# Attention stacks: interleaved rows, two load rounds, own semaphores for the main rows

### What does this kernel compute?

```python
def _mha(q, k, v, wq, wk, wv, wo):
    B, S, d = q.shape
    dh = d // H
    qh = (q @ wq).reshape(B, S, H, dh)
    kh = (k @ wk).reshape(B, S, H, dh)
    vh = (v @ wv).reshape(B, S, H, dh)
    scores = jnp.einsum('bqhd,bkhd->bhqk', qh, kh) / jnp.sqrt(jnp.asarray(dh, q.dtype))
    attn = jax.nn.softmax(scores, axis=-1)
    ctx = jnp.einsum('bhqk,bkhd->bqhd', attn, vh).reshape(B, S, d)
    return ctx @ wo
...
for c in range(NUM_NOD):
    ...
    q = ew[c, 0] * (nodes[in_q] @ We[eq] + be[eq])
    k = ew[c, 1] * (nodes[in_k] @ We[ek] + be[ek])
    v = ew[c, 2] * (nodes[in_v] @ We[ev] + be[ev])
    o = _mha(q, k, v, Wq[c], Wk[c], Wv[c], Wo[c])
    nodes[c] = act_w[c] * o + q
...
x = x + _L0_attn_a_ref(_layernorm(x, axis=-1), ...)
x = x + _L0_ffn_ref(_layernorm(x, axis=-1), ...)
x = x + _L0_attn_b_ref(_layernorm(x, axis=-1), ...)
x = x + _L0_ffn_ref(_layernorm(x, axis=-1), ...)
```

### Which lines change?

- Rows: in both stacks the 16 rows of one part stand 4 partitions apart (main) or 2 apart (rest) where they stood side by side; q and k have the same order.
- Semaphores: the 8 main moves of q and of k each count on q_main and k_main, the 4 rest moves on q_stacked and k_stacked. The rounds wait for the main ones, the first score of a unit for the rest.
- Opening: SyncE's loads wait for no memset. The rows of ones are no longer set by VectorE and GpSimd in place; one small tile is set and copied by 4 DMAs. VectorE makes parts 0 and 1 of k, then of q (with rspread as the second scratch), and both parts 2 last; k's main moves start after k's part 1 on SyncE's queue, q's main moves after q's part 1 on ScalarE's.
- The rounds ahead are cut in 44 and 8; the first maxima are turned in between.
- In "first", v has its own load and semaphore, and the loads of q and k are issued a unit earlier; GpSimd splits k ahead of the second maxima.

The diff, cut to its core (new semaphores and the tile ones are left out):

```diff
 K_PART = (0, 1, 0, 1, 2, 0)
-PART_ROW = (0, 16, 32, 48, 0, 16)
+PART_ROW = (0, 1, 2, 3, 0, 1)
+PART_STEP = (4, 4, 4, 4, 2, 2)
 SHIFT_ROW = 32
...
 LEAD = 13
+FIRST_MAX = 44
 RING = 16
...
-    constants = 4 if ffn else 3
-    constants1 = 3 if ffn else 2
+    constants = 3 if ffn else 2
+    constants1 = 1 if ffn else 0
     with ExitStack() as ctx:
...
         A_BANK, B_BANK, PV_BANK = 0, 3, 7
-        load_count = 64 if ffn else 80
+        load_count = 64
...
             if a == 0 and b == 1:
-                pe.wait_ge(s.q_stacked, cnt(ua, 192, 192))
-                pe.wait_ge(s.k_stacked, cnt(ua, 192, 192))
+                pe.wait_ge(s.q_main, cnt(ua, 128, 128))
+                pe.wait_ge(s.k_main, cnt(ua, 128, 128))
             rows = slice(64 * b, 64 * b + KMAIN)
...
             pe.wait_ge(s.b_taken, probs_out)
+            if step == 0 and not ffn:
+                pe.wait_ge(s.v_loaded, cnt(u, 16, 16))
             if kb == 0:
...
                     wait(pe, s.b_taken, rb.count_before(u, kind, key))
+                    if step == 0 and i == 0:
+                        pe.wait_ge(s.q_stacked, cnt(u, 64, 64))
+                        pe.wait_ge(s.k_stacked, cnt(u, 64, 64))
                     if kb == 0 and i == 0:
...
                 pe_turned(b_banks(("v", 0)), xv, w1[:, WF_V:WF_V + P]).then_inc(s.b_filled, 1)
-            for key in ra.ahead:
+            for key in ra.ahead[:FIRST_MAX]:
                 wait(pe, s.a_taken, ra.count_ahead(key) - 3)
...
             pe.wait_ge(s.const, constants)
-            pe.wait_ge(s.const1, constants1)
+            wait(pe, s.const1, constants1)
+            pe.wait_ge(s.ones_moved, 64)
             wait(pe, s.b_taken, rb.count_ahead(("max", 0)) - 2)
             pe_turn_max(pe, b_banks(("max", 0)), 0, 0).then_inc(s.b_filled, 1)
+            for key in ra.ahead[FIRST_MAX:]:
+                wait(pe, s.a_taken, ra.count_ahead(key) - 3)
+                pe_round(pe, 0, 0, key)
             pe_unit(pe, 0, 0, "first")
...
+        def stack_row(eng, p, parts, stack, part_of, j, b, stacked):
+            row, at, step = 64 * b + PART_ROW[j], 4 * (b if j < 4 else 1 - b), PART_STEP[j]
+            eng.dma_start(stack[p][row:row + step * (DH - 1) + 1:step, at:at + 4, :], parts[64 * b:64 * b + 64, part_of[j], :]
+                          ).then_inc(stacked, 16)
+        def stack_main(eng, p, parts, stack, part_of, stacked, halves=(0, 1)):
+            for j in range(4):
+                for b in halves:
+                    stack_row(eng, p, parts, stack, part_of, j, b, stacked)
+        def stack_rest(eng, p, parts, stack, part_of, stacked):
+            for j in range(4, PARTS):
+                for b in range(2):
+                    stack_row(eng, p, parts, stack, part_of, j, b, stacked)
         @block.scalar
...
                 act_v(act, ("v", 0), 0, rb.count_ahead(("v", 0)), 3)
+            act.wait_ge(s.step, 6)
+            stack_main(act, 0, q_parts, qs, Q_PART, s.q_main, halves=(1, 0))
             act.wait_ge(s.b_filled, rb.count_ahead(("max", 0)))
...
+        def split_first(dve, src, tmp, parts, made, steps):
+            dve.wait_ge(*made)
+            nc.vector.tensor_copy(parts[0], src).then_inc(s.step, 1)
+            dve.wait_ge(s.step, steps + 1)
+            nc.vector.tensor_tensor(tmp, src, parts[0], ALU.subtract).then_inc(s.step, 1)
+            dve.wait_ge(s.step, steps + 2)
+            nc.vector.tensor_copy(parts[1], tmp).then_inc(s.step, 1)
+        def rest_first(tmp, parts, done):
+            nc.vector.tensor_tensor(parts[2], tmp, parts[1], ALU.subtract).then_inc(done, 1)
         def split(eng, ns, src, tmp, parts, n, order, done):
...
-            steps = 3 * order if isinstance(n, int) and n == 0 else n * 18 - 9 + 3 * order
+            steps = 3 * order if n == 0 else n * 18 - 9 + 3 * order
             step = s.step
...
-            wait_apart(eng, s.const, made, (s.k_stacked, cnt(n, 192)), (s.q_split, cnt(n, 1)))
+            eng.wait_ge(*made)
+            eng.wait_ge(s.k_main, cnt(n, 128))
+            eng.wait_ge(s.k_stacked, cnt(n, 64))
+            eng.wait_ge(s.q_split, cnt(n, 1))
             split(eng, ns, kf[:, :], rest[:, :], [k_parts[:, j] for j in range(3)], n, order, s.k_split)
...
-            wait_apart(eng, s.const, made, (s.q_stacked, cnt(n, 192)), (s.k_split, cnt(n, 1, 1)))
+            eng.wait_ge(*made)
+            eng.wait_ge(s.q_main, cnt(n, 128))
+            eng.wait_ge(s.q_stacked, cnt(n, 64))
+            eng.wait_ge(s.k_split, cnt(n, 1, 1))
             split(eng, ns, qf[:, :], rest[:, :], [q_parts[:, j] for j in range(3)], n, order, s.q_split)
...
         def _(dve):
-            if not ffn:
-                for rows in (slice(32, 64), slice(96, P)):
-                    nc.vector.memset(qf[rows, :], 0.0).then_inc(s.padded, 1)
-                    nc.vector.memset(kf[rows, :], 0.0).then_inc(s.padded, 1)
-            nc.vector.tensor_copy(ident16[:, :], ident[:, :]).then_inc(s.const, 1)
-            for b in range(2):
-                row = 64 * b + SHIFT_ROW
-                nc.vector.memset(ks[0][row:row + 3, 4 * (1 - b):4 * (1 - b) + 4, :], 1.0).then_inc(s.const, 1)
+            nc.vector.memset(ones[:, :], 1.0).then_inc(s.const, 1)
             if ffn:
+                nc.vector.tensor_copy(ident16[:, :], ident[:, :]).then_inc(s.const, 1)
                 nc.vector.memset(vs[0][:, :, :, DH:2 * DH], 1.0).then_inc(s.const, 1)
             else:
+                for rows in (slice(32, 64), slice(96, P)):
+                    nc.vector.memset(kf[rows, :], 0.0).then_inc(s.padded, 1)
+                    nc.vector.memset(qf[rows, :], 0.0).then_inc(s.padded, 1)
                 dve.wait_ge(s.padded, 4)
-            split_k(dve, nc.vector, 0, 0, (s.b_taken, rb.count_ahead(("k", 0))) if ffn else (s.loaded, load_count))
-            split_q(dve, nc.vector, 0, 1, (s.b_taken, rb.count_ahead(("qh", 0))) if ffn else (s.loaded, load_count))
+            k_part, q_part = [k_parts[:, j] for j in range(3)], [q_parts[:, j] for j in range(3)]
+            split_first(dve, kf[:, :], rest[:, :], k_part,
+                        (s.b_taken, rb.count_ahead(("k", 0))) if ffn else (s.loaded, load_count), 0)
+            split_first(dve, qf[:, :], rspread[:, :], q_part,
+                        (s.b_taken, rb.count_ahead(("qh", 0))) if ffn else (s.loaded, load_count), 3)
+            dve.wait_ge(s.step, 6)
+            rest_first(rest[:, :], k_part, s.k_split)
+            rest_first(rspread[:, :], q_part, s.q_split)
+            if not ffn:
+                nc.vector.tensor_copy(ident16[:, :], ident[:, :]).then_inc(s.const, 1)
             for key in ra.ahead:
...
             nxt = kind != "last"
+            k_ahead = nxt and not ffn
+            if k_ahead:
+                split_k(pool, nc.gpsimd, n, 0, (s.loaded, cnt(n, load_count, load_count)))
             if kind == "first":
-                pool_max(pool, u, 1, n, 0, rb.count_ahead(("max", 0)))
+                pool_max(pool, u, 1, n, int(k_ahead), rb.count_ahead(("max", 0)))
             else:
-                pool_max(pool, u, 1, n, 0, rb.count_in_unit_before(u, kind, ("max_next", 0)))
+                pool_max(pool, u, 1, n, int(k_ahead), rb.count_in_unit_before(u, kind, ("max_next", 0)))
+            if nxt and not k_ahead:
+                split_k(pool, nc.gpsimd, n, 1, (s.b_taken, rb.count(u, kind, ("k_next", 0))))
             if nxt:
-                split_k(pool, nc.gpsimd, n, 1, (s.b_taken, rb.count(u, kind, ("k_next", 0))) if ffn
-                        else (s.loaded, cnt(n, load_count, load_count)))
                 split_q(pool, nc.gpsimd, n, 2, (s.b_taken, rb.count(u, kind, ("qh_next", 0))) if ffn
...
         def _(pool):
-            for b in range(2):
-                row = 64 * b + SHIFT_ROW
-                nc.gpsimd.memset(ks[1][row:row + 3, 4 * (1 - b):4 * (1 - b) + 4, :], 1.0).then_inc(s.const1, 1)
-            pool.wait_ge(s.const1, 2)
             if ffn:
                 nc.gpsimd.memset(vs[1][:, :, :, DH:2 * DH], 1.0).then_inc(s.const1, 1)
-                pool.wait_ge(s.const1, 3)
+                pool.wait_ge(s.const1, 1)
             if not ffn:
...
-        def sp_stack(sp, n, p, parts, stack, part_of, split_done, stacked):
-            sp.wait_ge(split_done, cnt(n, 1, 1))
-            for j in range(PARTS):
-                for b in range(2):
-                    row, at = 64 * b + PART_ROW[j], 4 * (b if j < 4 else 1 - b)
-                    sp.dma_start(stack[p][row:row + DH, at:at + 4, :], parts[64 * b:64 * b + 64, part_of[j], :]
-                                 ).then_inc(stacked, 16)
+        def sp_stack_k(sp, n, p):
+            sp.wait_ge(s.k_split, cnt(n, 1, 1))
+            stack_main(sp, p, k_parts, ks, K_PART, s.k_main)
+            stack_rest(sp, p, k_parts, ks, K_PART, s.k_stacked)
+        def sp_stack_q(sp, n, p):
+            sp.wait_ge(s.q_split, cnt(n, 1, 1))
```

(49 more changed lines are left out.)

### What did one profiled run look like?

One profiled execution on the slowest core, in us unless ns is written; L12 is line 12 of the kernel. 1 busy time (PEld: TensorE's weight loads), 2 busy tenths in 40 slices (PEclk: granted clock), 3 DMA queues, 4 the chain that ended last, 5 costly groups with the idle time before them and its releaser, 6 DMA issues. The chain is left out here.

```text
span 6209.5 us, 105480 instructions
## 1 busy us (share of the span) xinstructions
PE 5652.7 (91%) x40004; PEld 1747.9 (28%) x40004; DVE 5161.1 (83%) x8771; ACT 4329.4 (70%) x5084; POOL 1465.8 (24%) x1665
## 2 busy tenths in 40 slices
PE   4699994999999999999996876799999999999996
PEld 4122221222222222222222332222222222222221
DVE  4789884888888888888884997788888888888885
ACT  2377772777777777777775554477777777777774
POOL 0122110221221122122113896122122122112211
PEclk8799995999999999999998998799999999999998
DMA  3442422433443443442421332443443343344341
GB/s 127 69 75 58 62 45 61 87 67 79 91 71 75 92 79 67 93 90 60 88 49 55 122 122 93 74 92 63 84 92 66 80 92 69 77 91 75 71 81 50
DMA packets 275110, 486.77 MB, mean 78 GB/s; under 512 B 81968, under 2 KB 103600, under 8 KB 273584
## 3 DMA queue, kind: packets, MB, share of 16 engines
q1 hardware_dynamic: 274608, 480.09, 37.4%
HBM read 219.29 MB, written 48.91 MB: 43 GB/s over the span
## 5 line engine op out<-in xcount | busy, mean ns | idle before, releaser
L847 DVE TENSOR_REDUCE ffn_half_max<-banks 128x1 f32<-128x512 f32 x6144 | 3799.7, 680 | 583.6 <-PE banks L600 556.2
L721 ACT ACTIVATE ffn_probs<-banks 128x1024 f32<-128x1024 f32 x3072 | 2977.3, 1021 | 701.6 <-PE banks L617 679.9
L617 PE MATMUL banks<-ffn_q_stack,ffn_k_stack 64*128 64x512 bf16 (+1 forms) x12288 | 2435.9, 379 | 42.3 <-DMA ffn_q_stack<-ffn_max_rows 11.3
L600 PE MATMUL banks<-ffn_k_stack,ffn_q_stack 64*128 64x512 bf16 x6144 | 2155.9, 386 | 64.2 <-DMA ffn_q_stack<-ffn_q_parts 57.5
L627 PE MATMUL banks<-ffn_probs,ffn_v 128*32 128x512 f32 x12288 | 1635.6, 604 | 0.0
L617 PEld LDWEIGHTS banks<-ffn_q_stack,ffn_k_stack 64*128 64x128 bf16 (+1 forms) x12288 | 728.7, 94 | 1545.9 <-ACT ffn_probs L721 1048.6
L600 PEld LDWEIGHTS banks<-ffn_k_stack,ffn_q_stack 64*128 64x128 bf16 x6144 | 571.6, 94 | 933.8 <-DVE ffn_half_max L847 688.1
L847 DVE TENSOR_REDUCE first_half_max<-banks 128x1 f32<-128x512 f32 x1024 | 634.3, 681 | 89.6 <-PE banks L600 87.0
L824 POOL CAST ffn_max_parts<-ffn_negmax 128x16 bf16<-128x16 f32 x192 | 37.9, 197 | 2784.0 <-DVE ffn_negmax L852 2760.7
L721 ACT ACTIVATE first_probs<-banks 128x1024 f32<-128x1024 f32 x512 | 497.7, 1021 | 156.4 <-PE banks L617 153.9
L617 PE MATMUL banks<-first_q_stack,first_k_stack 64*128 64x512 bf16 (+1 forms) x2048 | 409.2, 386 | 33.0 <-DMA first_q_stack<-first_max_rows 23.0
(11 more groups left out here) (226 smaller groups left out, 3833.9 us busy)
## 6 DMA issues: line engine op xcount, KB each, us to landing
ffn_k_stack<-ffn_k_parts SPq DMA_DIRECT2D x576, 128.0 KB
ffn_q_stack<-ffn_q_parts SPq DMA_DIRECT2D x576, 128.0 KB, 9.5
scan_c_dma<-scan_bc SPq DMA_DIRECT2D x64, 512.0 KB, 3.7
ffn_xk<-node_values SPq DMA_DIRECT2D x48, 512.0 KB, 4.5
ffn_xq<-node_values SPq DMA_DIRECT2D x48, 512.0 KB, 5.7
ffn_xv<-node_values SPq DMA_DIRECT2D x48, 512.0 KB, 7.2
ffn_oT<-ffn_ctx_sb SPq DMA_DIRECT2D x768, 32.0 KB, 2.1
ffn_xr<-node_values SPq DMA_DIRECT2D x48, 512.0 KB, 4.2
```

Of the source, the lines that this page charges most:

```text
L600: nc.tensor.matmul(a_bank(key), qs[pa][rows, 4 * b + pair, qb * P:(qb + 1) * P], ks[pa][rows, 4 * b + pair, half * HALF:(half + 1) * HALF] ...
L617: return nc.tensor.matmul(out[:, b, :], ks[p][rows, at, kb * P:(kb + 1) * P], qs[p][rows, at, (g % 2) * HALF:(g % 2 + 1) * HALF], start=ma ...
L721: nc.scalar.activation(probs[:, at:at + 2, :], b_banks(key), ACT.Exp).then_inc(s.b_taken, 1)
L847: nc.vector.tensor_reduce(half_max[:, g % 2, r % 2, (r % 8) // 2, b, r // 8:r // 8 + 1], a_bank(key), AX.X, ALU.max, negate=True).then_inc ...
```

### How fast was the old version?

| what | value |
|---|---|
| median of 3 executions | 6210.72 us (6203.92 to 6216.08) |
| profiled execution | 6211.25 us |
| its span in the trace | 6209.5 us |
| TensorE (PE) busy | 5652.7 us, 91% |
| VectorE (DVE) busy | 5161.1 us, 83% |
| ScalarE (ACT) busy | 4329.4 us, 70% |
| GpSimd (POOL) busy | 1465.8 us, 24% |
| mean busy share of the 16 DMA engines, q1 | 37.4% |
| mean granted clock of TensorE | 0.955 |

### What did the forecast say?

The prediction took TensorE to bound the steady units and sought the gain in the three openings, where it stands idle. Its terms, 18 + 25 + 10.5 = 54 us plus 6 for the rows, gave 60 us: 6151 us, range 6120 to 6175.

### Did it help?

Change in run time: -1.7%.

| kernel | median, us | ratio to before (95% interval) |
|---|---|---|
| before | 6210.72 (6203.92 to 6216.08) | |
| after | 6104.51 (6102.44 to 6105.60) | 0.9832 (0.9818 to 0.9846) |

The kernel is 106 us faster; 60 us were forecast, with a range of 6120 to 6175 us. The spans of the profiled executions differ by the same 106 us (6209.5 and 6103.6).

What follows compares the result with a forecast made beforehand.

Steps and rivals of the forecast that it cites:

- what bounds ffn's steady units: Steady units: TensorE bounds, busy 794.21 of 800 us, so changed waits and moves win at most 6 us in 800.
- The way to the other side: Steady units: spread writes or new waits disturb TensorE's reads, 1.5 us in each of 56 units, 6235 us; slower 0.05.
- the steady units of first: No gain of their own forecast; TensorE was said to wait for the stacks only at the openings.
- the rate of the moves: Openings: rows apart may give a third more rate, 3 to 5 us more per opening; 6 us counted in all.
- earlier and fewer moves: Openings: loads at once, waiting for 16 moves, not 24; first round 18 us earlier in first, 12.5 in each ffn.
- First's k split: Opening of first: with loads at once and long memsets dropped, the split comes 10 us earlier than 177.40.
- the turn after 44 rounds: Openings: maxima turned after 44 rounds hide the 3.57 us wait before the first score, three times: 10.5 us.
- 18 + 25 + 10.5 + 6: First's opening 18 us, the two ffn openings 25, the hidden waits 10.5, the rows apart 6: 60 us.

### Why was the prediction right in direction and too small?

**The main cause.** The change won 106 us, and the larger share comes from the rows that stand apart. With the rows alone the kernel took 6148.28 us, 61 us less than before; with everything but the rows it took 6183.20 us, 79 us more than the kernel after. What the rows do is to speed up the moves between SBUF partitions. With 16 adjacent partitions as a move's destination the moves of an opening ran at 129 GB/s with all DMA engines full; with a part's 16 rows 4 partitions apart they run at 227 GB/s, also with the engines full, and with the main rows 2 apart at 229. Over a whole run the median packet of 2 KB took 235 ns and now 84, a larger ratio than that of the rates; in the opening, where two queues fill the engines, it took 273 ns and now 159.

**Right: what bounds ffn's steady units.** TensorE was said to be busy 794.21 of 800 us there, with little to win. It is busy 794.42 of 800 us after. The way to the other side that was named, spread writes that disturb TensorE's reads in the steady units, therefore did not come. That TensorE waits for the stacks only at the openings was not quite so in ffn either: the kernel before has six short waits for the maxima's rows in ffn's units, 4.2 us in all, and after has none.

**Wrong: the steady units of first.** The prediction took that one window for all steady units, and said that TensorE waits for the stacks only at the openings. It had not looked at first's own units. There TensorE waited 19.4 us in seven places, beside 3.6 us in the opening, for the maxima's rows: two small moves of 12 KB in all, queued behind 24 moves of 128 KB, whose first packet started 5.9 to 8.7 us after their issue, where it took 1.4 to 1.5 us with nothing ahead. Six of the seven waits were joined by a stretch of 3.4 or 6.8 us at 1.2 GHz. The Trainium skill, page DMA: Bandwidth & Descriptors, section Queues, rings and completion order, says that descriptors on one DMA engine are consumed in ring order; the trace agrees, as the small moves wait out the large ones. First's eight units, from the first score to the start of ffn1, took 758.0 us before and 730.5 after, 27.5 us that the forecast had at zero. With the rows alone they took 729.3 us, with all but the rows 772.9, and with the loads put back to their old place in the kernel after the whole took 6104.43 us, as after: the rate of the moves won this, the earlier loads nothing. With all but the rows, VectorE waited 14.9 us for the move of the softmax's sums and TensorE 11.4 us for VectorE; the earlier loads, issued ahead of that move, are the likely reason, but no run changed them alone while the rows stood side by side.

**Wrong in size: the rate of the moves.** The forecast named the rows as a possible speed-up of a third, worth 3 to 5 us in each opening, and counted 6 us in all for it, less than its own 9 to 15. The rate rose by three quarters (129 to 227 GB/s), and the rows brought each first round 9.1 to 9.5 us nearer to the call's start on the kernel before, 8.1 to 10.2 in the full change: 28 us where 6 were counted. The Trainium skill, page SBUF - State Buffer, section Door 1: The DMA port swizzle, says that four adjacent partitions share a DMA port, as do the four 32 higher, so that 16 neighbours reach four ports, and 16 rows 2 or 4 apart reach eight. The runs agree: 2 and 4 apart are equal, both 1.8 times the rate of neighbours; the size of the groups they do not test. By that page's figures (16 ports, 435 GB/s) an estimate is 109 GB/s through four ports and 218 through eight; measured were 129 and 227 to 229, and since consecutive moves alternate between the halves of SBUF, some overlap may explain that both are over the estimate, which no run tested.

**About right: earlier and fewer moves.** The forecast gave 18 us in first and 12.5 in each ffn to loads that go at once, shorter memsets, and a wait for 16 moves in place of 24. With everything but the rows the first round came 15.3, 9.5 and 8.2 us earlier after the call's start: 33 us where 43 were counted. First's k split was forecast 10 us earlier and came 10.2 earlier; the moves from there on were valued too high. In ffn the loads gave 3.2 us for a forecast of 3.6 (the k split comes 13.0 us after the start, not 16.2).

**Right: the turn after 44 rounds.** 10.5 us were forecast. From first round to first score it takes 30.7 us in place of 35.0 in all three openings, 12.8 us; with all 52 rounds ahead again the kernel took 6120.32 us, 16 us more.

**The sum.** Forecast 18 + 25 + 10.5 + 6 = 60 us. Measured: 73.8 us in the openings (27.7, 23.5 and 22.6, from call's start to first score) and 27.5 us in first's units are 101 of the 106; 1.4 us lie before first starts and 3.1 in ffn2's units, where the kernel before had five waits for the maxima's rows, 3.1 us in all. The openings alone would have ended at 6137 us, within the range; first's units put the time below it.

### What carries over to other kernels?

A mean over one stage's window says nothing of another stage with the same code: ask for the waits of the bounding engine over the whole trace and look at every place and count, small ones too. A move between SBUF partitions is priced by which partitions it writes: where the DMA share is over 1 at a low rate, spread the rows of one move before buying queues or earlier issues. A small urgent move issued behind a batch on the same queue waited here for nearly the whole batch, so a faster batch can be worth as much far from the place where it is awaited.

### What was not expected of the hardware?

With only the destination's partitions changed, the median packet of 2 KB between SBUF partitions took 84 ns in place of 235, and the queue's share of the DMA engines' time fell from 37.4% to 24.4% of the span for the same 480.09 MB. A second queue did not raise the rate with the rows side by side: windows of 5 us show 120 to 132 GB/s, the engines full, against 129 with one. Short idle times of TensorE, 1.8 to 4.1 us in first's units, were joined by 3.4 or 6.8 us at 1.2 GHz, so 27.5 us went with waits that add up to 19.4 us.
